# Reordering softplus, sums, mean, gates and the FFN weight around the last projections of a fused attention, scan and FFN kernel

**Trace summary.** How to read it: one execution, slowest core, us unless ns; L and a number is a source line. 1 busy time by engine, 2 the same in 40 slices (tenths; PEclk the granted TensorE clock), 3 DMA queues, 4 the chain that set the end, 5 groups by cost and what they waited for, 6 DMA issues and landing times.

```text
span 174.7 us, 3482 instructions; the slowest of 8 cores (172.7 to 174.7 us)
## 1 busy us (share of the span) xinstructions
PE 145.9 (84%) x965; PEld 130.5 (75%) x965; DVE 96.5 (55%) x215; ACT 76.6 (44%) x217; POOL 62.1 (36%) x87
## 2 busy tenths in 40 slices
PE   5723999899999999999994999698989967996323
PEld 5623898799898999999994988696779855985210
DVE  1281655678457466495381118449625628699541
ACT  2232058858648544445333418385113367710010
POOL 4064045650400200001038995202526997580000
PEclk9985599999999999999997569999965699999985
DMA  3999999300000000000035000000001600000000
GB/s 51 249 294 276 342 296 201 90 0 0 4 0 4 2 0 4 4 0 4 0 49 193 0 0 4 0 2 2 4 0 13 229 0 6 2 0 0 2 4 15
DMA packets 6289, 10.23 MB, mean 59 GB/s; under 512 B 925, under 2 KB 3902, under 8 KB 6142
## 3 DMA queue, kind: packets, MB, share of 16 engines
q1 hardware_dynamic: 6270, 10.00, 21.3%
HBM read 9.92 MB, written 0.08 MB: 57 GB/s over the span
## 4 chain that ended last, share of the span: by engine, by line
PE 61%; DVE 10%; issue 9%; ACT 6%; DMA 5%; SPq 3%; POOL 2%; DVEq 0%; ACTq 0%; POOLq 0%
PE bank L1304 10%; PE bank L1287 6%; DMA decay<-wq 5%; PE bank L1306 5%; PE bank L1355 4%; PE bank L1268 4%; DVE state L1068 4%; PE bank L1271 3%; PE bank L1274 3%; PE bank L1278 3%; PE bank L1277 3%; PE bank L1441 3%; PE bank L1424 2%; ACT decay L753 2%; PE bank L1338 2%
## 5 line engine op out<-in xcount | busy, mean ns | idle before, releaser
L1304 PE MATMUL bank<-rows,ptH 128*128 128x386 f32 (+1 forms) x104 | 35.3, 390 | 1.1 <-DVE qpL L940 0.7
L724 ACT ACTIVATE ptH<-bank 128x384 fp32r<-128x384 f32 (+1 forms) x32 | 16.4, 518 | 27.8 <-PE bank L1287 27.4
L954 DVE TENSOR_REDUCE cmax<-bank 128x1 f32<-128x384 f32 (+2 forms) x32 | 18.2, 568 | 17.3 <-PE bank L1278 17.1
L1306 PE MATMUL bank<-rows,ptL 128*128 128x194 f32 (+1 forms) x104 | 26.9, 259 | 0.0
L965 DVE TENSOR_TENSOR ptL<-bank,ptH 128x384 fp32r<-128x384 f32 (+1 forms) x32 | 18.7, 588 | 14.5 <-ACT ptH L724 14.3
L1304 PEld LDWEIGHTS bank<-rows,ptH 128*128 128x128 f32 (+1 forms) x104 | 20.6, 198 | 1.5 <-issue 1.5
L1306 PEld LDWEIGHTS bank<-rows,ptL 128*128 128x128 f32 (+1 forms) x104 | 20.8, 200 | 0.1
L1068 DVE TENSOR_TENSOR_SCAN state<-decay,bank 128x512 f32<-128x512 f32 x16 | 18.8, 1206 | 3.0 <-PE bank L1424 1.8
L716 ACT ACTIVATE prob<-bank,nmax 128x384 f32<-128x384 f32 (+2 forms) x32 | 17.2, 594 | 0.7 <-DVE nmax L958 0.6
L1287 PE MATMUL bank<-ident,prob 128*128 128x128 f32 (+1 forms) x104 | 17.4, 285 | 0.0
L648 POOL TENSOR_TENSOR decay<-state,bcr 128x512 f32<-128x512 f32 x8 | 10.1, 1270 | 18.5 <-DVE state L1068 18.5
(11 more groups left out here) (245 smaller groups left out, 274.2 us busy)
## 6 DMA issues: line engine op xcount, KB each, us to landing
decay<-wq SPq DMA_DIRECT2D x4, 256.0 KB, 8.6
decay<-wk SPq DMA_DIRECT2D x4, 256.0 KB, 8.7
wo_s<-wo SPq DMA_DIRECT2D x1, 1024.0 KB, 11.1
bcr<-bc_scratch SPq DMA_DIRECT2D x2, 512.0 KB, 4.9
ct<-bc_scratch SPq DMA_DIRECT2D x2, 512.0 KB, 5.1
state<-ctxT SPq DMA_DIRECT2D x4, 192.0 KB, 6.3
bcr<-ctx SPq DMA_DIRECT2D x2, 288.0 KB, 9.5
state<-ctxT SPq DMA_DIRECT2D x2, 256.0 KB, 5.6
```

Of the source, the lines that this page charges most:

```text
L954: ins = dve.tensor_reduce(cmax[:, t % 2, c:c + 1], bank[c][:, 0:n], AX.X, ALU.max)
L1304: pe.matmul(o_of(t)[:, 0:RW], ptH[i % PT_BUFS][0:m, k, :], rows[0:m, k0 + k, :], start=k0 + k == 0, stop=False)
L1306: last = pe.matmul(o_of(t)[:, 0:RH], ptL[i % PT_BUFS][0:m, k, :], rows[0:m, k0 + k, 0:RH], start=False, stop=k0 + k == KT - 1)
```

**Old kernel.**

| what | before |
|---|---|
| median of 3 runs | 177.48 us |
| the profiled execution, its own time | 176.28 us |
| its span (slowest core, number 5; the cores 172.7 to 174.7) | 174.7 us |
| mean granted TensorE clock, by core | 0.887 to 0.916 |
| PE busy | 145.9 us (84%) |
| VectorE (DVE) busy | 96.5 us (55%) |
| ScalarE (ACT) busy | 76.6 us (44%) |
| GpSimd (POOL) busy | 62.1 us (36%) |
| chain that ended last | PE 61%, DVE 10%, issue 9%, ACT 6%, DMA 5% |

**Reference program.**

```python
x = x + cross_attention(layernorm(x), ctx)        # 16 heads of 64, softmax over 1601 keys, Wq Wk Wv Wo, bo
x = x + ssm(layernorm(x))
x = x + ffn(layernorm(x))                         # x and weight rounded to fp6 blocks of 32, then x @ w.T + bias

def ssm(x):                                       # one chunk of 64 tokens per batch element
    xn = rmsnorm(x) * norm_w
    delta_lo, B, C = split(xn @ x_proj_w.T)       # 16, 64, 64
    dt = softplus(delta_lo @ dt_proj_w.T + dt_proj_b)
    for each token:                               # h is 256 x 64
        h = exp(dt * A) * h + dt * B * xn
        y = sum(h * C, over the 64 states)
    return (y + xn * D) @ out_proj_w.T
```

**Modification.** On ScalarE the first part's b_high and rsqrt come ahead of the copy of a transposed group in step 25, and its softplus goes from step 26 to the end of step 27; the copy of the FFN weight goes behind the last part's decays. On the PE four sums ("reduce") of the first part stand between other items ahead of the last part's u: the first two before the last transposes and before the last output projection. The FFN weight's transposes and the mean's rows move, and the last part's eight sums get a new order. VectorE gates chunks 4 to 7 of the last part after all scans, where it gated 0, 1, 6 and 7 between them; the eighth sum goes from VectorE to the PE. Some PSUM banks are exchanged, and waits change with them.

```diff
-STAGES = {"project": [24], "rc_rep": [24], "b_high": [25], "rsqrt": [25], "b_low": [25], "rs": [25], "dt_bias": [26],
-          "softplus": [26], "dt": [27], "dtx": [27], ...
+STAGES = {"project": [24], "rc_rep": [24], "b_low": [24], "rs": [25], "dt_bias": [26],
+          "dt": [27], "dtx": [27], ...
 def gate_on_dve(p, i):
-    return p == LAST and i in (0, 1, 6, 7)
-def reduce_on_dve(p, i):
-    return p == LAST and i == 7
+    return p == LAST and i >= 4
...
-    red_ps = [[bank[h][:, 0:256] if p == LAST else bank[2][:, 256 * h:256 * h + 256] ...
-    fw_ps, c_ps, out_ps, var_ps, fT_ps = bank[4], bank[4], bank[5], bank[6], bank[2]
+    red_ps = [[bank[2 * h][:, 0:256] if p == LAST else bank[1][:, 256 * h:256 * h + 256] ...
+    fw_ps, c_ps, out_ps, var_ps, fT_ps = bank[3], bank[4], bank[5], bank[6], bank[1]
...
 # GpSimd, after the last tile
-            tail(LAST, "dta", 1)
-            tail(LAST, "dta", 2)
+            for i in range(1, 4):
+                tail(LAST, "dta", i)
             tail(0, "gate", 6)
-            tail(LAST, "dta", 3)
             tail(LAST, "seed", 1)
             tail(LAST, "dta", 4)
+            tail(LAST, "dta", 5)
             tail(0, "gate", 7)
-            tail(LAST, "dta", 5)
-            for i in range(2, 6):
+            for i in range(4):
                 tail(LAST, "gate", i)
 # ScalarE, in the tiles
+                    if t == TILES - 2 and c == 1:
+                        tail(0, "b_high", 0)
+                        tail(0, "rsqrt", 0)
                     if t >= 1:
                         high_of_group(t - 1, c)
...
                     if c == 3:
                         exp_of_chunk(t, 0)
+                    if t == TILES - 2 and c == 3:
+                        tail(0, "softplus", 0)
 # ScalarE, after the last tile
-            tail(LAST, "fw", 0)
             tail(LAST, "seed_decay", 0)
             tail(LAST, "dtx_low", 0)
             for i in range(6):
                 tail(LAST, "decay", i)
                 act_decays(i)
+            tail(LAST, "fw", 0)
 # VectorE, after the last tile
             tail(LAST, "scan", 2)
+            tail(LAST, "scan", 3)
             tail(LAST, "mean", 0)
-            tail(LAST, "gate", 0)
-            tail(LAST, "scan", 3)
-            tail(LAST, "gate", 1)
-            tail(LAST, "scan", 4)
-            tail(LAST, "scan", 5)
-            tail(LAST, "scan", 6)
-            tail(LAST, "gate", 6)
+            for i in range(4, 8):
+                tail(LAST, "scan", i)
+            for i in range(4, 8):
+                tail(LAST, "gate", i)
             for i in range(2):
                 tail(0, "bank", i)
             tail(0, "y", 0)
-            tail(LAST, "scan", 7)
-            tail(LAST, "gate", 7)
-            tail(LAST, "reduce", 7)
 # PE: waits
 fw:      + pe.wait_ge(s_scan[LAST], 6)
 rows:    - pe.wait_ge(s_wdT, 1)       + pe.wait_ge(s_bL, NP)
 reduce (first part):  - pe.wait_ge(s_o, TILES)   + pe.wait_ge(s_ptL, NG * TILES)
 # PE, after the last tile
             tail(0, "u", 5)
+            tail(0, "reduce", 0)
             transpose_o(last)
             project_out(last - 1)
             project_v(last)
             tail(0, "u", 6)
+            tail(0, "reduce", 1)
             project_out(last)
             tail(LAST, "project", 0)
             tail(0, "u", 7)
-            tail(LAST, "fw", 0)
-            for i in range(SG[0]):
-                tail(0, "reduce", i)
+            tail(0, "reduce", 2)
             tail(LAST, "dtx_cols", 0)
+            tail(0, "reduce", 3)
             tail(LAST, "u", 0)
             tail(LAST, "u", 1)
-            tail(0, "reduce", 4)
+            tail(LAST, "rows", 0)
             tail(LAST, "u", 2)
             tail(LAST, "u", 3)
+            tail(LAST, "u", 4)
+            tail(0, "reduce", 4)
+            tail(LAST, "u", 5)
             tail(0, "reduce", 5)
-            tail(LAST, "rows", 0)
-            tail(LAST, "u", 4)
+            tail(LAST, "u", 6)
             tail(0, "reduce", 6)
-            tail(LAST, "u", 5)
-            tail(LAST, "reduce", 0)
-            tail(LAST, "u", 6)
+            tail(LAST, "u", 7)
             tail(0, "reduce", 7)
-            tail(LAST, "u", 7)
-            for i in range(1, 7):
+            tail(LAST, "fw", 0)
+            for i in (0, 1, 4, 2, 5, 3, 6, 7):
                 tail(LAST, "reduce", i)
```

More of the change, by code:

```diff
@@ L73, in tile_groups_needed @@
     return -(-HEADS_IN[p] * (t - FIRST_TILE[p] + 1) // 4)
-STAGES = {"project": [24], "rc_rep": [24], "b_high": [25], "rsqrt": [25], "b_low": [25], "rs": [25], "dt_bias": [26],
-          "softplus": [26], "dt": [27], "dtx": [27], "dta": [28, 28, 28, 28, 29, 30, 30, 31], "b_diag": [28, 28, 28, 28],
+STAGES = {"project": [24], "rc_rep": [24], "b_low": [24], "rs": [25], "dt_bias": [26],
+          "dt": [27], "dtx": [27], "dta": [28, 28, 28, 28, 29, 30, 30, 31], "b_diag": [28, 28, 28, 28],
           "dtx_cols": [28], "dtx_low": [28], "decay": [29, 29, 30, 30, 31], "u": [29], "scan": [30]}
@@ L83 @@
 TIMETABLE = [(step, k, i, name) for k, (name, at) in enumerate(STAGES.items()) for i, step in enumerate(at)]
-TIMETABLE = sorted((step, POOL_BY_TURNS.index(f"{name} {i}") if f"{name} {i}" in POOL_BY_TURNS else -1 if k < 9 else 99, k, i, name)
+TIMETABLE = sorted((step, POOL_BY_TURNS.index(f"{name} {i}") if f"{name} {i}" in POOL_BY_TURNS else -1 if k < 7 else 99, k, i, name)
                    for step, k, i, name in TIMETABLE)
@@ L216, in build_program @@
     wsq0 = sb("wsq_part0", [P, PARTS[0][1]])
-    dsum = sb("dsum", [P, PARTS[LAST][1]])
     xD = [sb("xD" + i, [P, 2, n]) for i, n in per_part]
@@ L273, in build_program @@
     bc_ps = [(bank[0] if p == LAST else misc)[:, 0:n] for p, (_, n) in enumerate(PARTS)]
-    z_ps = [(bank[1] if p == LAST else misc)[:, n:3 * n].rearrange("p (h q) -> p h q", h=2) for p, (_, n) in enumerate(PARTS)]
+    z_ps = [(bank[2] if p == LAST else misc)[:, n:3 * n].rearrange("p (h q) -> p h q", h=2) for p, (_, n) in enumerate(PARTS)]
     ms_ps = [misc[:, 3 * n:4 * n] for _, n in PARTS]
     bT_ps = [bank[5][0:K3, 0:STATE] if p == LAST else misc[0:K3, P:P + STATE] for p in range(NP)]
-    dtxT_ps = [(bank[5] if p == LAST else misc)[0:K3, 2 * P:4 * P] for p in range(NP)]
+    dtxT_ps = [(bank[0] if p == LAST else misc)[0:K3, 2 * P:4 * P] for p in range(NP)]
     def ps_pair(b, k):
@@ L284, in build_program @@
     xw1, xD1 = (ps_pair(bank[0], k) for k in range(2))
-    red_ps = [[bank[h][:, 0:256] if p == LAST else bank[2][:, 256 * h:256 * h + 256] for h in range(2)] for p in range(NP)]
-    fw_ps, c_ps, out_ps, var_ps, fT_ps = bank[4], bank[4], bank[5], bank[6], bank[2]
+    red_ps = [[bank[2 * h][:, 0:256] if p == LAST else bank[1][:, 256 * h:256 * h + 256] for h in range(2)] for p in range(NP)]
+    fw_ps, c_ps, out_ps, var_ps, fT_ps = bank[3], bank[4], bank[5], bank[6], bank[1]
     mean_ps = bank[0][0:NQ, 3 * P:3 * P + 1]
@@ L1077, in tail @@
                     mark(dve.tensor_reduce(ysum[p][:, i, :], red_ps[p][i].rearrange("p (k q) -> p q k", q=n), AX.X, ALU.add))
[L1078 to L1081, removed]
                 if name == "mean":
@@ L1087, in tail @@
                     sync()
-                    if p == LAST:
-                        link(dve.tensor_tensor(ysum[p][:, 1, :], ysum[p][:, 1, :], dsum[:], ALU.add))
                     dve.tensor_tensor(yT[:, :, tok], ysum[p][:], spread(rs1, p), ALU.mult).then_inc(s_y, 1)
@@ L1376, in tail @@
                         pe.wait_ge(s_last_ao, 1)
+                        pe.wait_ge(s_o, TILES)
                     for k in range(2):
@@ L1387, in tail @@
                     pe.wait_ge(s_fwq, QUANT_OPS)
+                    pe.wait_ge(s_scan[LAST], 6)
                     for k in range(4):
@@ L1392, in tail @@
                 if name == "rows":
-                    pe.wait_ge(s_wdT, 1)
-                    pe.wait_ge(s_dxL, NP)
+                    pe.wait_ge(s_bL, NP)
                     for h in range(2):
@@ L1398, in tail @@
                         pe.matmul(out_ps[0:NQ, HW * h:HW * h + HW], rc[:, h, :], ident[:], start=h == 0, stop=False)
+                    pe.wait_ge(s_dxL, NP)
                     for m in range(PAIRS):
@@ L1433, in tail @@
                     per = 256 // n
-                    half = [k for k in range(NCH[p]) if chunk(p, k)[0] == h and not reduce_on_dve(p, k)]
+                    half = [k for k in range(NCH[p]) if chunk(p, k)[0] == h]
                     if p < LAST and i == 0:
-                        pe.wait_ge(s_o, TILES)
+                        pe.wait_ge(s_ptL, NG * TILES)
                     if p == LAST and i == half[0]:
                         pe.wait_ge(s_dtx[p], 1)
+                        pe.wait_ge(s_dxL, NP)
                     pe.wait_ge(*gate_done(p, i))
```

**Predicted.** TensorE was taken to bound the kernel where the change acts, busy 9.82 and 9.41 of 10.00 us in two half-clock stretches. Gains of 2.2 + 4.2 + 2.1 = 8.5 us off 177.5 us gave 169.0 us, range 165.5 to 173.5 us.

**Effect.** The edit cost 1.8% of the run time.

The changed kernel takes 180.53 us (median of 4 runs, 179.94 to 181.49); the kernel before took 177.49 us beside it (177.03 to 177.99). The ratio is 1.0176, with a 95% interval of 1.0109 to 1.0243: about 1.8% slower. The forecast was 169.0 us, with 165.5 to 173.5 as its range, so both the size and the side were missed.

The account below looks back on a forecast made before the run.

Parts of the forecast that it names:

- the gap before the V projection: Before the last tiles: softplus behind the copy of oT and the next exponential removes about 2.2 us of the PE's 2.40 us wait.
- the 10 us of half-clock work behind it: Slow stretch right behind the V projection gap: if the clock stays up, mostly PV matmuls shrink, counted as 4.2 us.
- which its later users can bear: GpSimd's decays, before the last tiles: they start some 1.2 us later, claimed bearable for the later users.
- the dtx transposes would no longer stand behind four sums: Tail, last part: only one sum stands before them; GpSimd's spread of B and seed exponent limit the gain to about 2 us.
- the two sums between the projections may keep the clock up: Second slow stretch: filling gaps may keep the clock up, worth 1 to 3 us, counted for half.
- 2.1 us of gain for the tail: Behind the last tiles: the prediction's total gain for the tail, 2.1 us in all.
- the two sums would add some 1.5 us to the path where they stand: Between the projections: two sums add some 1.5 us to the path and take the same work from later.
- the PE's own queue would bound the end: End of the kernel: bound by the PE's queue, since the eighth sum comes back to it; no separate size given.
- The way to the other side: Clock falls elsewhere, added sums delay the output projection, later decays and B rows hold up scans: 178.5 us; slower 0.04.

**Why the prediction was wrong.**

The main cause of the slowdown is one operation of VectorE that is kept waiting while GpSimd works. The change makes the PE and VectorE reach the normalization of tile 5, a step of the attention, at 100 us instead of 107 us, and so in the middle of GpSimd's run of twelve multiplications (96.4 to 108.4 us). The first step of the normalization is a multiplication from SBUF to SBUF, the second one reads two tensors from SBUF. The first one took 5.29 us instead of 0.31 us, and 5.28 or 5.29 us on each of the eight cores; the PE, which waits for the scan behind it, stood still for 6.57 us (1.45 us before), and its granted clock was 0.53 on average from 104 to 122 us (1.00 before). With tile 5 normalized from the PSUM bank, so that each operation has at most one SBUF tensor as input, VectorE took 0.42 and 0.41 us for the two steps, the PE's gap was 1.14 us, its clock stayed at 1.00 until 122 us, and the same order took 172.23 us against 180.53 us: 2.6% less than the kernel before. (The same reading from PSUM was not tried on the kernel before, so how the 2.6% divide between it and the change is open.) With only the moves of b_high, rsqrt, b_low and softplus put into the kernel before, and the old order behind the last tile, the first step was held for 5.28 to 5.30 us and the kernel took 180.80 us, as much as with the whole change. With only the first step moved to ScalarE, the hold went to the second step (4.92 or 4.93 us) and the time stayed at 180.65 us.

The Trainium skill, page "SBUF — State Buffer", section "Who interferes with whom", names these operations: a VectorE instruction with two SBUF inputs (against a GpSimd instruction that reads SBUF), or a tensor_scalar in a two-port mode, contends with GpSimd for a shared port pair, and whichever starts first keeps the other out for its whole instruction. The traces agree on which operations are held: the first step (a tensor_scalar) and the second from SBUF are, and ptL, an operation between them with one input in PSUM, is not. That the first step ran in a two-port mode is not shown; it took 0.31 us from SBUF and 0.42 us from PSUM. The traces differ on how long: the hold lasts over the rest of one GpSimd multiplication and five more, each about 1.0 us, where that rule by itself would let VectorE in after one. The measured length is what counts here.

Point by point:

- **That about 2.2 us of the gap before the V projection would go** was right. The V projection started 2.60 us earlier and without a gap.
- **That the 10 us of half-clock work behind it would shrink by 4.2 us** was right up to 98 us. The PE reached the dtx transposes of the first 32 tokens 7.03 us earlier, where 2.2 + 4.2 = 6.4 us were counted. The 4.2 us do not follow from the row they were drawn from (0.57 us against 0.36 us makes 3.7 us of 10), but the stretch gave 4.4 us.
- **That these 6.4 us would last to the end of the kernel, as GpSimd's work starts only some 1.2 us later, "which its later users can bear"**, is the step that failed. It put the meeting of VectorE and GpSimd at nothing; it cost 5.0 us of VectorE's time at once, and in the half-clock stretch behind the PE's gap the kernel lost 5.1 us more. GpSimd's multiplications started 1.36 us later (95.00 to 96.36 us). The step looked only at who waits for GpSimd's data, and not at who is kept waiting while it works. Before, the half clock had kept the PE back until 107.2 us, just behind the end of GpSimd's run at 106.84 us. On cores 2, 3 and 6 of the kernel before, which got there at 103.3 to 104.2 us, olow already took 1.33 to 1.35 us instead of 0.31. Giving the PE its speed back was what brought on the collision. GpSimd's delay only made it longer: had its run stood where it did before, the place where VectorE was let in would have come at 103.9 instead of 105.3 us, so by an estimate from these rows some 3.6 of the 5 us would have been lost all the same.
- **That the dtx transposes would no longer stand behind four sums, for about 2 us**, was right in its place and worth nothing at the end. They came 0.5 us behind dtx instead of 3.2 us, but now the PE stood still for 2.84 us before them, and for 1.98 us once more at 142 us. Its clock fell at about 142 us, and 142 to 156 us, mostly PE work, ran at 0.52. From dtx to the last part's y the lag behind the kernel before grew from 2.37 to 4.16 us. The same stretch of the kernel before ran at 1.00:

```profile
142.00:156.00 14.00, 12.28 (x79) 10.65 (x80) 10.72 (x12) 9.62 (x38) 10.65 (x11) 1.00 0.01 2
```

- **That the two sums between the projections may keep the clock up in 128 to 138 us, counted for half of 1 to 3 us**, was right about the clock (1.00 instead of 0.50). With the two sums put back behind the last projection it fell at 123 to 130 us again. But the fall was put off, not avoided: in the changed kernel it came at 138 to 142 us, and VectorE's scans then waited for the PE up to 1.61 us at a time. The new tail without the moves of b_high, rsqrt, b_low and softplus took 179.19 us, a ratio of 1.0111 (1.0064 to 1.0159), where the prediction's sum had 2.1 us of gain for the tail. (The 2.1 us do not come out of the terms given for them either: about 2 us for dtx and half of 1 to 3 us for the clock are 2.5 to 3.5 us, or 1.0 to 2.0 us with the 1.5 us of the added sums taken off.) Which item of the tail costs this is open: with the two sums put back the ratio was 1.0140 with an interval of 1.0010 to 1.0271, which does not tell the two kernels apart. The new gates and the eighth sum were not tried by themselves.
- **That the two sums would add some 1.5 us to the path where they stand, and that the PE's own queue would bound the end**: between the third u of the first 32 tokens and the last output projection the lag grew by 0.2 us only, although the sums had been added, as this work now ran at the full clock. In the end VectorE does wait for the PE, 2.42 and 1.30 us before the last two reductions of the banks, as was said.
- **The way to the other side** was named as the clock falling elsewhere together with late decays, at 178.5 us, with a chance of 0.04 for slower. The clock did fall elsewhere, but behind a hold that was not thought of, so that the named time lies near the measured one is luck in part.

The two parts of the change do not add up. The moves of b_high, rsqrt, b_low and softplus alone had a ratio of 1.0203, the new tail alone 1.0111, and both together 1.0176. With the moves alone the clock was low from about 104 to 120 and from 130 to 140 us, and on three cores again from about 145 to 152 us; with both parts it was low from about 104 to 120 and from 140 to 155 us. Why the two costs do not add was not tried further.

**What to carry to other kernels.**

Before an engine is sped up past a wait, look at what runs at the time at which it will arrive, and not only at what it waits for now: a VectorE operation that reads two SBUF tensors, or is a tensor_scalar from SBUF to SBUF, was kept out here for 5 us beside a close run of GpSimd operations. Reading one operand from PSUM was enough here to be free of it. When a half-clock stretch is taken away, ask where the next gap of the PE lies and whether the work behind that gap is PE-bound, as a fall can cost more there: here the PE was busy for 12.3 of 14 us at half clock, and the lag grew by 1.8 us.

**What the runs showed of the hardware that was not expected.**

- In the changed kernel the hold of VectorE ended at the same place in GpSimd's list on all eight cores: not at a border between the two kinds of multiplication (dt * A and the spread of B, which take turns), of which it passed five, but at the first border between two of the first kind. On three cores of the kernel before VectorE arrived as the last of the four multiplications at the run's end had just begun; it was held to the run's end and took 1.33 to 1.35 us, about one operation of GpSimd more than by itself. Why VectorE is let in at the one border and not at the other was not tried.
- Whether a PE gap of 2.4 us brings the clock down varies from core to core in one execution. With the new tail and b_high, rsqrt, b_low and softplus in their old places the gap was 2.39 to 2.41 us on all eight; cores 3, 4 and 6 kept 1.00 behind it, while the other five fell to 0.50. One of the five, core 7, was back at 1.00 by 98 us, and the others only after 100 us.
- A stretch at half clock lasted from about 94 to 104 us and from 128 to 138 us on the page's core of before, though the PE was busy for 9.82 and 9.41 of 10 us in them. With tile 5 normalized from PSUM, the tail's stretch lasted about 24 us on cores 0 and 6 (126 to 150 us), and on core 4 about 14 us (131 to 145 us).
